# First-layer attention scores as fp32 row tiles instead of stacked bf16 parts

## The diff under test

The first layer's q and k are kept in fp32, with their bias, in one tile. For every chunk and half of the queries (a unit, 16 for each graph), each head is one fp32 matmul with 32 rows, at the row group where that head's features already lie; the four heads write the four PSUM banks 0 to 3. A piece is now two heads of one half, of the same size as before (128 x 1024). The order on TensorE is now scores of units 0 and 1, and then denominators and values of unit u, and scores of unit u+2. The 32 stacking DMAs and VectorE's two rounds of low parts for this layer are gone. The order on VectorE and ScalarE within a chunk stays.

```diff
-TERMS0 = [[(0, 0), (0, 1), (1, 0), (0, 2)], [(2, 0), (1, 1), (1, 2)]]
-K0 = [len(t) * DH0 for t in TERMS0]
...
+        qk0 = parts[:, :, :, :].rearrange("p a b n -> p (a b n)").bitcast(F32)[:, 0:2 * N].rearrange(
+            "p (a n) -> p a n", a=2)
...
+        def piece0(n):
+            c, half, pair = n // H0, n // 2 % 2, n % 2
+            at = H0 * (c % 2) + 2 * pair
+            return maps[:, at:at + 2, half * HALF:(half + 1) * HALF]
...
-            def stacks0(b, ahead, side):
...
-                for h in range(H0):
-                    for t, pair in enumerate(TERMS0[0]):
...
-                        stack[h].by(sp.dma_start(dst, src), 16)
...
-            def early_high_parts(b, ahead):
+            def early_qk(b, ahead):
...
-                    part_h.by(act.activation(parts[:, u, 0, :].rearrange("p (a n) -> p a n", a=2),
-                                             ps[:, 2 * u:2 * u + 2, :], ACT.Identity, bias=bcol[:, u:u + 1]))
+                    qk0_ready.by(act.activation(qk0[:, u, :].rearrange("p (a n) -> p a n", a=2),
+                                                ps[:, 2 * u:2 * u + 2, :], ACT.Identity, bias=bcol[:, u:u + 1]))
...
-                    p0_ready.by(act.activation(maps[:, n % 8, :], maps[:, n % 8, :], ACT.Exp))
-                    if n >= H0 and n % H0 == H0 - 1:
-                        sums_out(n // H0 - 1)
+                    p0_ready.by(act.activation(piece0(n), piece0(n), ACT.Exp))
+                    if c and n % H0 == H0 - 1:
+                        sums_out(c - 1)
...
-            def early_low_parts(b, ahead, u):
...
-                    clip_ready.by(ve.scalar_tensor_tensor(
-                        maps[:, n % 8, :], ps[:, 2 * (n % 2):2 * (n % 2) + 2, :].rearrange("p a n -> p (a n)"),
-                        -CLIP, limit_t[:, c, :], ALU.max, ALU.min))
+                    half, pair = h // 2, h % 2
+                    limit = limit_t[:, c:c + 1, half * HALF:(half + 1) * HALF].broadcast_to([P, 2, HALF])
+                    clip_ready.by(ve.scalar_tensor_tensor(piece0(n), ps[:, 2 * pair:2 * pair + 2, :], -CLIP, limit,
+                                                          ALU.max, ALU.min))
...
-                    if it == 1 and not last:
-                        early_low_parts(b, 1, 1)
...
-                def scores0(n):
...
-                    for half in range(2):
-                        for s in range(2):
-                            ins = pe.matmul(ps[:, 2 * (n % 2) + half, :],
-                                            stk[0:K0[s], 2 * h + s, c * P:(c + 1) * P],
-                                            stq[0:K0[s], 2 * h + s, half * HALF:(half + 1) * HALF],
-                                            start=(s == 0), stop=(s == 1))
-                    s0_ready.by(ins)
+                def scores0(u):
+
+                    c, half = u // 2, u % 2
+                    for h in range(H0):
+                        if u and h % 2 == 0:
+                            pe.wait_ge(clip_ready.sem, clip_ready.at(b, 2 * u - 1 + h // 2))
+                        rows = slice(DH0 * h, DH0 * (h + 1))
+                        ins = pe.matmul(ps[:, h, :], qk0[rows, 1, c * P:(c + 1) * P],
+                                        qk0[rows, 0, half * HALF:(half + 1) * HALF], start=True, stop=True)
+                        if h % 2:
+                            s0_ready.by(ins)
...
                 def denominators0(c, half):
+                    pe.wait_ge(p0_ready.sem, p0_ready.at(b, H0 * c + 2 * (half + 1)))
                     if half == 0:
-                        pe.wait_ge(p0_ready.sem, p0_ready.at(b, H0 * (c + 1)))
...
-                for n in range(H0):
-                    scores0(n)
-                for c in range(NT):
-                    for k in range(H0):
-                        if c + 1 < NT:
-                            scores0(H0 * (c + 1) + k)
-                        (denominators0, values0)[k // 2](c, k % 2)
+                scores0(0)
+                scores0(1)
+                for u in range(2 * NT):
+                    denominators0(u // 2, u % 2)
+                    values0(u // 2, u % 2)
+                    if u + 2 < 2 * NT:
+                        scores0(u + 2)
```

More of the change, by code:

```diff
@@ L158, in program @@
         resid = maps[:, 0:2, :]
-        resid0 = (hT[:, :], flat(bufc[:, :, :]))
         ctx2 = maps[:, 4:8, :].rearrange("p t (s n) -> p (t s) n", n=HALF)
+        qk0 = parts[:, :, :, :].rearrange("p a b n -> p (a b n)").bitcast(F32)[:, 0:2 * N].rearrange(
+            "p (a n) -> p a n", a=2)
         sign = parts[:, :, :, :].rearrange("p a b n -> p (a b) n")[:, 0:4, :]
@@ L195, in program @@
         v_ps = signal("v_ps", 2)
-        part_h = signal("part_h", 4)
-        parts_ready = signal("parts_ready", 4)
+        qk0_ready = signal("qk0_ready", 2)
+        part_h = signal("part_h", 2)
+        parts_ready = signal("parts_ready", 2)
         v_ready = signal("v_ready", 2)
-        stack = [signal(f"stack{h}", 16 * (2 * len(TERMS0[0]) * (h < H0) + 2 * len(TERMS2)))
+        stack = [signal(f"stack{h}", 16 * 2 * len(TERMS2))
                  for h in range(H1)]
@@ L252, in program @@
         dve = signal("dve_chain", DVE_CHAIN)
-        dve_early = signal("dve_early_chain", 6)
+        dve_early = signal("dve_early_chain", 2)
         pool = signal("pool_chain", POOL_CHAIN)
@@ L345, in batch @@
                     x_landed.by(sp.dma_start(xin[:, :, :], x_v[b + 1]), 16)
-                sp.wait_ge(part_h.sem, part_h.at(b, 4))
+                sp.wait_ge(part_h.sem, part_h.at(b, 2))
                 for h, high in [(0, True), (0, False)] + [(h, None) for h in range(1, H1)]:
                     if (h, high) == (0, False):
-                        sp.wait_ge(parts_ready.sem, parts_ready.at(b, 4))
+                        sp.wait_ge(parts_ready.sem, parts_ready.at(b, 2))
                     for t, pair in enumerate(TERMS2):
@@ L358, in batch @@
                                                  ones_b[0:1, :].unsqueeze(1).broadcast_to([1, H1, N])), 16)
-                if not last:
-                    stacks0(b, 1, 0)
-                    stacks0(b, 1, 1)
                 sp.wait_ge(x_done.sem, x_done.at(b, 2))
                 x_stored.by(sp.dma_start(out_v[b], xr[:, :, :]), 16)
-            stacks0(0, 0, 0)
-            stacks0(0, 0, 1)
             if B > 1:
@@ L566, in batch @@
                 for n in range(H0 * NT):
+                    c = n // H0
                     act.wait_ge(clip_ready.sem, clip_ready.at(b, n + 1))
-                    p0_ready.by(act.activation(maps[:, n % 8, :], maps[:, n % 8, :], ACT.Exp))
-                    if n >= H0 and n % H0 == H0 - 1:
-                        sums_out(n // H0 - 1)
+                    p0_ready.by(act.activation(piece0(n), piece0(n), ACT.Exp))
+                    if c and n % H0 == H0 - 1:
+                        sums_out(c - 1)
                 norm_relu(0)
@@ L628, in batch @@
                 if not last:
-                    early_high_parts(b, 1)
+                    early_qk(b, 1)
                 for g in range(2):
@@ L636, in _ @@
             early_turn_out(0, 0)
-            early_high_parts(0, 0)
+            early_qk(0, 0)
             if B > 1:
@@ L810, in low_parts @@
                     for u in range(2):
-                        ve.wait_ge(part_h.sem, part_h.at(b, 2 + u + 1))
+                        ve.wait_ge(part_h.sem, part_h.at(b, u + 1))
                         acc = ps[:, 2 * u:2 * u + 2, :].rearrange("p a n -> p (a n)")
@@ L1101, in batch @@
                                                    ALU.subtract))
-                if not last:
-                    early_low_parts(b, 1, 0)
                 ve.wait_ge(csum_out.sem, csum_out.at(b, 2))
@@ L1135, in _ @@
             early_values(0, 0)
-            early_low_parts(0, 0, 0)
-            early_low_parts(0, 0, 1)
             if B > 1:
@@ L1228, in top_across @@
                     top_ps.by(pe.matmul(ps[:, 7, 0:nh], ones[0:nh, 0:P], dmdiag[0:nh, 0:nh], start=True, stop=True))
-                pe.wait_ge(parts_ready.sem, parts_ready.at(b, 2))
+                pe.wait_ge(qk0_ready.sem, qk0_ready.at(b, 2))
                 pe.wait_ge(v_ready.sem, v_ready.at(b, 1))
-                def scores0(n):
[L1236 to L1240, removed]
-                    for half in range(2):
-                        for s in range(2):
-                            ins = pe.matmul(ps[:, 2 * (n % 2) + half, :],
-                                            stk[0:K0[s], 2 * h + s, c * P:(c + 1) * P],
-                                            stq[0:K0[s], 2 * h + s, half * HALF:(half + 1) * HALF],
-                                            start=(s == 0), stop=(s == 1))
-                    s0_ready.by(ins)
+                def scores0(u):
[8 more added lines that the diff above has]
+                            s0_ready.by(ins)
                 def denominators0(c, half):
```

(7 more changed lines are left out.)

## What the kernel has to compute

```python
q = (x @ Wq.T + bq).reshape(B, N, H, Dh).transpose(0, 2, 1, 3)      # H = 4, Dh = 32
k = (x @ Wk.T + bk).reshape(B, N, H, Dh).transpose(0, 2, 1, 3)
v = (x @ Wv.T + bv).reshape(B, N, H, Dh).transpose(0, 2, 1, 3)
scores = jnp.einsum('bhnd,bhjcd->bhnjc', q, kc) / jnp.sqrt(jnp.asarray(Dh, dtype=q.dtype))
scores = jnp.clip(scores, -10.0, 10.0)
scores = jnp.where(mask == 0, jnp.asarray(-10.0, scores.dtype), scores)
attn = jax.nn.softmax(scores, axis=-1)
ctx = jnp.einsum('bhnjc,bhjcd->bhnd', attn, vc)
```

## Where the time went without the edit

| | before |
|---|---|
| time, median of 3 (lowest to highest) | 4027.07 us (4027.0 to 4028.44) |
| profiled execution, span | 4022.8 us |
| PE, DVE, ACT, POOL busy | 70%, 69%, 42%, 22% |
| clip (L925), busy and mean of one | 307.4 us, 1202 ns x256 |
| idle before the clip, ended by the scores on PE | 162.4 us of 174.3 us |
| scores (L1243), busy, and idle ended by the stacks' DMAs | 296.1 us, 73.2 us |
| denominators (L1257), 128*32 fp32, busy and mean of one | 143.3 us, 639 ns x1024 |
| granted TensorE clock, 1067 to 1084.5 us (PE busy 10.09 us of 17.5) | 0.76 |
| granted TensorE clock, 1094 to 1154 us (PE busy 52.07 us of 60) | 1.00 |

### Profiler output for the unedited kernel

The page is one execution under the profiler, slowest core; times in us unless marked ns, Lnnn a source line. Parts: engine busy times, 40 slices in busy tenths (PEclk is TensorE's granted clock), DMA queues, the critical chain, the costliest instruction groups (busy, mean ns, idle before and its releaser), DMA issues.

```text
span 4022.8 us, 54574 instructions
## 1 busy us (share of the span) xinstructions
PE 2833.7 (70%) x16533; PEld 1226.6 (30%) x16693; DVE 2782.8 (69%) x7570; ACT 1690.6 (42%) x1901; POOL 869.9 (22%) x665
## 2 busy tenths in 40 slices
PE   2767866687667877669676695866958569586694
PEld 1243322422224232243323333233322333223332
DVE  4685576865877658776587766776667766778657
ACT  1453424544235442355433453344533435245351
POOL 0340023300243002330223302232022320233102
PEclk8887978888788887879878798887978879788797
DMA  3001010010100101001010000100001010010100
GB/s 99 7 1 32 1 43 6 1 32 1 43 6 2 31 1 43 6 7 26 1 43 6 13 20 1 43 6 19 15 1 43 6 24 9 19 24 1 30 3 6
DMA packets 64732, 72.62 MB, mean 18 GB/s; under 512 B 18672, under 2 KB 37744, under 8 KB 64432
## 3 DMA queue, kind: packets, MB, share of 16 engines
q1 hardware_dynamic: 64432, 68.95, 7.2%
HBM read 10.03 MB, written 4.19 MB: 4 GB/s over the span
## 4 chain that ended last, share of the span: by engine, by line
issue 53%; DVE 18%; PE 13%; POOL 8%; ACT 4%; SPq 2%; DMA 0%; DVEq 0%; POOLq 0%; another core or an unknown queue 0%; ACTq 0%
DVE maps L925 2%; DVE maps L895 2%; PE ps L1243 2%; SPq L339 2%; PE ps L1479 2%; PE ps L1257 2%; PE ps L1213 2%; PE ps L1203 2%; ACT maps L568 1%; PE ps L1194 1%; ACT parts L555 1%; POOL rstd L408 1%; PE ps L1310 1%; DVE maps L898 1%; DVE arena L870 1%
## 5 line engine op out<-in xcount | busy, mean ns | idle before, releaser
L1022 DVE CUSTOM_DVE_ANT_0 junk<-ps,block_n 128x512 bf16<-128x512 f32 x1024 | 664.8, 685 | 373.0 <-issue 367.9
L601 ACT ACTIVATE maps<-ps 128x1024 f32<-128x1024 f32 x512 | 522.4, 1024 | 428.5 <-PE ps L1382 393.8
L1361 PE MATMUL ps<-arena 96*128 96x512 bf16 x1024 | 425.8, 419 | 110.2 <-DMA arena<-ones_b 79.8
L555 ACT ACTIVATE parts<-maps,sd 128x1024 bf16<-128x1024 f32 x384 | 412.2, 1138 | 211.4 <-DVE maps L895 205.4
L408 POOL TENSOR_TENSOR rstd<-mv,neg_half 128x4 f32<-128x4 f32 x96 | 95.7, 1011 | 1625.7 <-DVE mv L774 1625.7
L925 DVE SCALAR_TENSOR_TENSOR maps<-ps,limit_t 128x1024 f32<-128x1024 f32 x256 | 307.4, 1202 | 174.3 <-PE ps L1243 162.4
L1380 PE MATMUL ps<-arena 97*128 97x512 bf16 x1024 | 399.8, 390 | 22.6 <-ACT arena L591 18.2
L568 ACT ACTIVATE maps<-maps 128x1024 f32<-128x1024 f32 x256 | 270.6, 1057 | 289.9 <-DVE maps L925 289.7
L895 DVE TENSOR_TENSOR maps<-parts,block_t 128x1024 bf16<-128x1024 bf16 x432 | 356.8, 884 | 15.8 <-ACT parts L555 9.1
L1382 PE MATMUL ps<-block_t,neg_ident_b 128*128 128x512 bf16 x920 | 356.8, 388 | 0.0
L1243 PE MATMUL ps<-arena 128*128 128x512 bf16 (+1 forms) x968 | 296.1, 429 | 78.4 <-DMA arena<-parts 73.2
(11 more groups left out here) (222 smaller groups left out, 4389.3 us busy)
## 6 DMA issues: line engine op xcount, KB each, us to landing
arena<-parts SPq DMA_DIRECT2D x192, 128.0 KB, 2.4
arena<-parts SPq DMA_DIRECT2D x768, 32.0 KB, 2.0
maps<-in_adj SPq DMA_DIRECT2D x1, 4096.0 KB, 12.7
xin<-in_x SPq DMA_DIRECT2D x8, 512.0 KB, 3.9
arena<-parts SPq DMA_DIRECT2D x64, 64.0 KB, 2.0
out_x<-xr SPq DMA_DIRECT2D x8, 512.0 KB, 3.2
wqkv<-in_L_gnn_w_qkv SPq DMA_DIRECT2D x1, 192.0 KB, 4.7
ffn<-in_L_gnn_w SPq DMA_DIRECT2D x2, 64.0 KB, 3.4
```

What stands on the lines that cost most here:

```text
L555: sign_ready.by(act.activation(sign[:, k % 4, :], src, ACT.Sign, bias=sd[:, jt, nh + h:nh + h + 1]))
L601: p2_ready.by(act.activation(maps[:, n % 4, :].rearrange("p (a n) -> p a n", a=2), ps[:, 2 * (n % 2):2 * (n % 2) + 2, :], ACT.Exp))
L1022: nat_used.by(ve.tensor_tensor_reduce(junk[:, n % 3, :], ps[:, 6 + n % 2, :], block_n[:, it, half * HALF:(half + 1) * HALF], 1.0, -3.0e38, ...
L1361: nat_ps.by(pe.matmul(ps[:, 6 + n % 2, :], stq[0:K2, h, it * P:(it + 1) * P], stk[0:K2, h, half * HALF:(half + 1) * HALF], start=True, sto ...
```

## Timing with the edit

Run time went up by 4.3%.

The changed kernel takes 4202.1 us (4201.71 to 4204.34) against 4027.03 us for the kernel before: ratio 1.0434, 95% interval 1.0421 to 1.0448. It is slower by 175 us, 2.1 times the 83 us that were forecast. The profiled execution spans 4200.6 us.

The account below looks back on a forecast made before the run. A first-layer loop of dependencies over chunks, no engine full, was to bound it: 21 to 22 us a graph lost, 11 given back, so 80 to 90 us more over eight graphs: 4110 us, 4030 to 4215 in eight cases of ten.

Parts of the forecast that it names:

- the price of the slow clock: First layer's chunk: values and scores after TensorE's pause run partly at 1.2 GHz, making 10.9 us a chunk 12.4.
- The loop of 10.9 us: First layer, dependencies in a row through one chunk, clip to scores of one pair: 10.9 us, 2.1 more than before.
- the stretch of 5.6 us to the fourth clip: Within a first-layer chunk, from the second clip through the inversion and two more clips: 5.6 us.
- longer chunks: First layer: 12.4 us a chunk, 3.6 more than 8.81, over six chunks: 21 to 22 us a graph lost.
- The start: Fourth layer's end to values of the first layer's second chunk: VectorE passes and stack waits go, 11 us a graph back.
- The row tiles: First layer's fp32 scores: two row tiles run side by side, about 0.95 us a pair; otherwise about 4190 us.
- The way it could have ended on the other side: Clock stays at 2.4 GHz, start gives back 16 us a graph against 13 lost: about 4003 us; faster had chance 0.14.

## Afterwards

### Why the prediction was right in direction and too small in size

**The cause, stated outright.** The change put TensorE's next scores behind values that wait for a copy which ScalarE makes after the chunk's last exponential. TensorE waited 246.4 us there, against zero before. With the copy moved ahead of the chunk's third exponential, and nothing else changed, the kernel took 3904.06 us instead of 4202.1, 3.1% under the kernel before. With the values moved behind the scores in TensorE's order instead, it took 4035.55 us. The pause that the order leaves also lowered TensorE's clock, to 0.76 in these chunks: with the order as changed and the pause filled with matmuls that held the clock at 1.00, it took 4072.77 us. So 129 of the 175 us went with the clock.

**The step that failed** is the price of the slow clock, together with what lies behind the loop. The forecast put the clock at 1.5 us a chunk (12.4 against 10.9). It cost 2.4 us (13.32 against 10.93 with the clock held at 1.00). The end of the layer and the rest of the graph were put at nothing, without a reason, and grew by 3.0 and 2.9 us a graph.

**The loop of 10.9 us: right.** The forecast added a clip, the stretch of 5.6 us to the fourth clip, an exponential, the copy, the values and scores of a pair to 10.9 us a chunk. With 16 extra bf16 matmuls in the pause, which held the granted clock at 1.00, a chunk took 10.93 us.

**The clock: right in kind, too small.** The forecast took 12.4 us a chunk, with values and scores after the pause partly at 1.2 GHz. Measured was (3783.88 - 3703.95) / 6 = 13.32 us at a granted clock of 0.76. In the eighth graph, from chunk 3 on (counted from 0), three whole groups after the pause (values 1.93, scores 2.09, denominators 1.94 us) ran at the lower level, 1.2 GHz, not two in part. The longest way through the chunk then no longer went by the clips of the first half of the queries: it went by five groups of TensorE in a row (values, scores, denominators, values, scores: 1.93 + 2.02 + 1.87 + 1.11 + 1.08 = 8.0 us). The slow clock did not only lengthen the terms of the sum, it changed which terms are in it. Filling the pause gave back 129 us in all.

**Three other terms of the sum were mis-sized or missing.** All six intervals from chunk 1 to chunk 7 of the kernel before were priced at 8.81 us, but the last one, with no scores left to make, took 6.61 us (3604.62 to 3611.23). The end of the layer, after the last wait for the copy, was taken as unchanged: in the eighth graph it grew from 4.92 to 7.87 us, since two groups of values with a group of denominators between them now follow that wait. With the clock held at 1.00 it still took 6.45 us, so about half of this is the clock and half the order. And the layer now hands a slow clock on: in the second graph the output projection behind it took 3.76 us instead of 2.02, and the projection after that 4.10 instead of 3.33. From the last wait for the copy the granted clock was 0.60 over 33.16 us, where it had been 0.72 over 30.46 us. For one graph:

| term, us a graph | forecast | measured, mean of eight graphs |
|---|---|---|
| longer chunks | +21.6 | +28.1 |
| end of the layer | 0 | +3.0 |
| rest of the graph | 0 | +2.9 |
| shorter start | -11 | -11.8 |
| sum | +10 to 11 | +22.2 |

In the eighth graph, where the chunks cost 29.3 us more, the 7.7 us that the first line lacks are 6 x (13.32 - 12.4) = 5.5 from the chunk and 8.81 - 6.61 = 2.2 from the last interval.

**The start: right.** About 5 us less at the fourth layer's end and 11 us less to the values of chunk 1 were forecast. In the second graph, from the same mark in the fourth layer, VectorE's end of that layer came at 32.27 us instead of 36.98 (1076.20 to 1108.47, and 1041.81 to 1078.79), and the values of chunk 1 after 51.65 us instead of 61.62. The first graph gained far more, 23.7 us; the mean of the other seven is 10.2.

**The row tiles: right.** The forecast took heads of 32 rows as running side by side, at 0.95 us for a pair. With the copy early, two heads alone took 1.13 us (4 records) and all four 1.14 us (8 records). The Trainium skill, "TensorE: Matmul & The Clock Gate", Part 3 (packing small matmuls), says that matmuls in different row groups run concurrently; this trace agrees, for fp32 with 512 columns, in that four took no longer than two. The scores' busy time fell by 76 us (296.1 to 219.9) although much of it ran at the lower clock, and none of that reached the end. The forecast also gave a time for row tiles that run one after the other, 13.8 us a chunk and about 4190 us (its own terms give about 4180). The measured 13.32 us and 4202 us lie close to that, but by chance: the tiles ran side by side, and the chunk was long by the wait and the clock.

**The way it could have ended on the other side** was named as the clock staying at 2.4 GHz, with 16 us a graph from the start, at about 4003 us. With the clock held at 1.00 the kernel took 4072.77 us. A full clock alone was not enough: in the eighth graph the chunks then still lost 14.9 us (65.60 against 50.66 us from chunk 1 to 7, where 13 were forecast), and the start gave 10 us, not 16. What would have turned it is the place of one copy.

### What to carry to other kernels

When the order of an in-order engine is changed, list every wait that each moved group brings with it, and follow each to what releases it: a wait that cost nothing (zero idle before the values) becomes part of the loop once other work is queued behind it. Then look at the engine that releases it, since here it was worth more to move the release than the waiter: one copy two exponentials earlier gave back 298 us, the values behind the scores 167. Price a pause on TensorE twice, by itself and by the matmuls at 1.2 GHz after it, and add the loop again with those durations, because the longest way may then be another one.

### What the runs showed of the hardware

- A long pause is not needed for the clock to fall. With the scores ahead of the values TensorE never waited over 0.86 us within chunks 1 to 5 of the eighth graph, yet the clock went from full to 0.83 over four of them (busy 34.69 of 40.87 us), and a chunk from 8.57 to 10.22 us with the same waits. With the copy early the waits were 0.68 us, busy 27.98 of 30.68 us, and the clock stayed at 1.00. In the kernel before, with a wait of 0.85 us in each of five chunks, busy 39.31 of 44.05 us, it was 1.00 as well.
- Work that does nothing can pay: 896 records of bf16 matmuls that no one reads, 203.1 us busy in the page of that kernel, made the whole kernel 129 us faster.
